# Router logits of a recurrent gate and mixture kernel: four column tiles of TensorE, and 8 transposes in place of 32

## The chip, the cores and the metric

One core of a Trainium2 chip runs the whole program in one launch. The metric is the device time of that launch in microseconds (us), lower is better. All arithmetic is in float32.

## The reference

The input x is 4096 tokens of 256 features. Layer 0 normalises x, passes it through a state-space convolution and multiplies the result by a gate. Layer 1 normalises again and combines attention over a few fixed offsets with a routed mixture of 32 experts. What matters here is the router of layer 1:

```python
xf = x.reshape(T, D)                        # T = 4096 tokens, D = 256
scores = jax.nn.softmax(xf @ Wg, axis=-1)   # Wg: 256 x 32 experts
weights, indices = jax.lax.top_k(scores, TOP_K)   # TOP_K = 4
...
for e in range(E):
    pos = jnp.nonzero(pair_expert == e, size=C, fill_value=P)[0]
    ...
```

The logits `xf @ Wg` are 4096 x 32 numbers. The kernel wants them with the tokens on the 128 partitions, so that VectorE (DVE) can take the four largest of the 32 in each row.

## The kernel before, in words

The kernel is a row of stages with a barrier of all engines between them. The engines' queues are written out by hand: each stage has one block of code for each engine, and semaphores order them. There is no scheduler, so the order in the code is the order on the engine.

Two stages matter.

`stage_mix0` (L873) ends layer 0. Its last part runs over 8 blocks (`NBK`) of 512 tokens. XN is the normalised block, XT the same with features on the partitions (each of the two feature halves `d` is 128 partitions; the columns are 32 groups `j` of 128 tokens, `XT[:, d, j, :]`). Token t lies at `XT[:, d, t % 32, t // 32]`, so a block of 512 consecutive tokens is 16 columns in each of the 32 groups (`block_columns`, L907). For block i:

- DVE scales two of the four chunks of 128 tokens (L1033), ScalarE (ACT) the other two (L952).
- TensorE (PE) turns the block by 8 transposes of 128x128 (L984), four into `tp[0]` and four into `tp[1]` ("half" 0 and 1).
- DVE copies half 0 to XT (L1038), ACT half 1 (L957).
- PE then multiplies: `logits(i - 1)` (L970), one block late, puts Wg (128 x 32, stationary) against 512 columns of XT, twice (d = 0, 1), and leaves 32 partitions x 512 columns in the bank `lgt`. A float32 matmul is two instructions, so the block is four MATMULs.
- DVE copies `lgt` to `LT` (L1014, `keep_logits`), one more block late.

The order on each engine around this is:

```python
# PE, L974 to L989
for i in range(NBK):
    transposes of block i        # half 0, then half 1
    if i: logits(i - 1)
logits(NBK - 1)
# DVE, L1030 to L1041
for i in range(NBK + 1):
    scale 2 chunks of block i; copy half 0 of block i - 1; if i >= 2: keep_logits(i - 2)
keep_logits(NBK - 1)
```

The transposes of block i wait for the copies of block i - 1 (`xt_taken`, L981), so the buffers `tp` are not doubled. When all is in LT, which is 32 partitions (experts) x 32 groups x 128 tokens, PE turns each group back by a transpose of 32x128 (L992): 32 of them, into the two banks `LG`, 32 columns each. Then comes the barrier (L914, and L88 and L89 between the layers). SyncE (SP) stores the normalised blocks to DRAM meanwhile (L927), and waits for their landing before the barrier.

`stage_projections_and_routing` (L1066) comes next. DVE reads LG: the 8 largest of each token (L1378), their places (L1381), then the routing tables, and later the difference of logits and maximum (L1423). PE makes the projections of 32 groups (L1198). No instruction of this stage starts before the barrier.

Of the kernel before, what the change touches and what calls it, by code (L numbers as in the profile page):

```python
# [11 lines left out]
ALU = mybir.AluOpType  # L12
# [3 lines left out]
P = 128  # L16
T, D = 4096, 256
# [5 lines left out]
NBK = NC // BC  # L23
# [6 lines left out]
NJ = T // P  # L30
NH, DH = 8, 32
NE, TOPK = 32, 4
# [12 lines left out]
SENT_EARLY = 27  # L45
CLEARS, CLEARS_FIRST, CLEARS_SECOND = SLOTS // 1024, 6, 9
NN = NG - 3


class Chain:  # L50
# [360 lines left out]
def stage_s4d_states(nc, d_skip, turns, EAA, EAB, CM, MB, MI2, ident, XN, Y, S, zero, xs_dram, v_dram, kp_dram):  # L411
# [3 lines left out]
    with Core(nc) as k:  # L415
# [44 lines left out]
        with nc.Block() as block:  # L460
# [208 lines left out]
            def _(sp):  # L669
# [4 lines left out]
                def store_taps(g):  # L674
                    sp.wait_ge(kt_taken, g + 1)
                    for q in range(2):
                        sp.dma_start(rows[q, g, :, :, 0:P], ktb[g % 2][q:q + 97:32, :, :]).then_inc(kp_stored[g % 2], 16)

                def load_table(g):
                    sp.wait_ge(kp_stored[g % 2], 32 * (g // 2) + 32)  # L680
                    if g >= 2:

                        sp.wait_ge(yt_ready, g - 1)
                    for i in range(2):
                        sp.dma_start(table[g % 2][:, i, :, :], toeplitz(kp_dram, g, i)).then_inc(loaded[g % 2], 16)
# [4 lines left out]
                for g in range(NG):  # L690
                    sp.wait_ge(v_ready, g + 1)
                    sp.dma_start(v_dram[g], V[g % 2][:].rearrange("p r h l -> p (r h l)")).then_inc(v_stored[g % 2], 16)
                    if g:
                        store_taps(g - 1)
                    if 0 <= g - 2 < NN:
                        load_table(g - 2)
# [8 lines left out]
def toeplitz(kp_dram, g, i):  # L705

    return bass.AP(kp_dram.tensor, (i * P + g * GH) * 2 * P, [[1, P], [2 * P, GH], [1, P]])


def stage_scan_and_outputs(nc, x, ln_w, ln_b, W4, S, XN, Yt, G0, X, ident, g0_dram, v_dram, kp_dram):  # L710
# [5 lines left out]
    XPARTS = 4  # L716
    NE_ = NG - NN
    with Core(nc) as k:
# [22 lines left out]
        with nc.Block() as block:  # L741

            @block.sync
            def _(sp):
                for n in range(NE_ + NG):
# [7 lines left out]
                    for i in range(2):  # L753
                        if n < NE_:
                            rows = toeplitz(kp_dram, NN + n, i)
                        else:
# [4 lines left out]
            def _(act):  # L761
# [9 lines left out]
                for g in range(NE_):  # L771
                    act.wait_ge(yt_ready, g + 1)
                    act.copy(Yt[:, NN + g, :, :], yt[g % 2][:]).then_inc(yt_taken, 1)
                for i, part in enumerate(parts):
# [9 lines left out]
            def _(pe):  # L784
                def near(n):
                    g = NN + n
                    pe.wait_ge(loaded[n % DEPTH], 32 * (n // DEPTH) + 32)
                    if n >= 2:
                        pe.wait_ge(yt_taken, n - 1)
                    for h in range(GH):  # L790
                        k0 = 32 * (h % 4)
                        for q in range(2):
                            last = pe.matmul(yt[n % 2][k0:k0 + NC, 2 * q + h // 4, :], XN4[:, :, q, g * GH + h],
                                             table[n % DEPTH][:, q, h, :], start=True, stop=True)
                    last.then_inc(yt_ready, 1)
# [49 lines left out]
            def _(ve):  # L845
# [9 lines left out]
                def gather(g):  # L855
                    ve.wait_ge(yv_ready, g + 1)
                    ve.wait_ge(yt_taken, max(0, g - NN + 1))
                    if g >= 2:
# [14 lines left out]
def stage_mix0(nc, X, w_qkv, w_gate, ws1, ws2, ws3, ident, XN, G0, Y, XT, WQKV, WS, LG, zero, xs_dram, x1_dram,  # L873
# [4 lines left out]
    with Core(nc) as k:  # L878
# [9 lines left out]
        tp = [k.ps(f"f_tp{b}", [P, D // P, 2 * P]) for b in range(2)]  # L888
        w_in, cleared = k.sem("f_w_in"), k.sem("f_cleared")
        WG = k.sb("f_wg", [P, D // P, NE])  # L890
        LT = k.sb("f_lt", [NE, NJ, P])
        lgt = [k.ps(f"f_lgt{b}", [NE, NJ, P // NBK]) for b in range(2)]
        lgt_ready, lgt_taken, lg_ready = k.sem("f_lgt_ready"), k.sem("f_lgt_taken"), k.sem("f_lg_ready")
        tp_ready, xt_taken = ([k.sem(f"f_{n}{b}") for b in range(2)] for n in ("tp_ready", "xt_taken"))

# [11 lines left out]
        def block_columns(i):  # L907

            return slice(i * P // NBK, (i + 1) * P // NBK)
# [4 lines left out]
        with nc.Block() as block:  # L914

            @block.sync
            def _(sp):
                sp.dma_start(WQKV[:], w_qkv.rearrange("(k p) n -> p k n", p=P)).then_inc(w_in, 16)
                sp.dma_start(WG[:], w_gate.rearrange("(k p) n -> p k n", p=P)).then_inc(w_in, 16)
                for dst, src in zip(WS, (ws1, ws3, ws2)):  # L920
                    sp.dma_start(dst[:], src.rearrange("(k p) n -> p k n", p=P)).then_inc(w_in, 16)
                sp.wait_ge(w_in, 16 * 5)
                clear_slots(sp, xs_dram, zero, cleared, CLEARS_SECOND, CLEARS)
                with sp.Fori(0, NBK) as i:
                    sp.wait_ge(xn1_ready, i + 1)
                    sp.wait_ge(xn1_scaled, i + 1)
                    sp.dma_start(dram_block(xn1_dram, i), block_of(XN, i)).then_inc(xn1_stored, 16)  # L927
                sp.wait_ge(xn1_stored, 16 * NBK)
                sp.wait_ge(cleared, 16 * (CLEARS - CLEARS_SECOND))
# [30 lines left out]
            @block.tensor  # L960
            def _(pe):
                def logits(i):
                    pe.wait_ge(w_in, 16 * 5)
                    for half in range(2):
                        pe.wait_ge(xt_taken[half], i + 1)
                    if i >= 2:

                        pe.wait_ge(lgt_taken, i - 1)
                    for d in range(D // P):
                        last = pe.matmul(lgt[i % 2][:], WG[:, d, :], XT[:, d, :, block_columns(i)],  # L970
                                         start=(d == 0), stop=(d == D // P - 1))
                    last.then_inc(lgt_ready, 1)

                for i in range(NBK):  # L974
                    for half in range(2):
                        if half == 0:
                            pe.wait_ge(xn1_ready, i + 1)
                        else:
                            pe.wait_ge(xn1_scaled, i + 1)
                        if i:  # L980
                            pe.wait_ge(xt_taken[half], i)  # L981
                        for d in range(D // P):
                            for u in range(2):
                                last = pe.transpose(tp[half][:, d, u * P:(u + 1) * P],  # L984
                                                    XN[:, BC * i + 2 * half + u, d * P:(d + 1) * P], ident[:])
                        last.then_inc(tp_ready[half], 1)
                    if i:
                        logits(i - 1)
                logits(NBK - 1)  # L989
                pe.wait_ge(lgt_taken, NBK)  # L990
                for j in range(NJ):
                    last = pe.transpose(LG[j // (NJ // 2)][:, j % (NJ // 2) * NE:(j % (NJ // 2) + 1) * NE], LT[:, j, :],  # L992
                                        ident[0:NE, 0:NE])
                last.then_inc(lg_ready, 1)
                pe.wait_ge(lg_ready, 1)

            @block.vector
            def _(ve):
# [13 lines left out]
                def keep_logits(i):  # L1012
                    ve.wait_ge(lgt_ready, i + 1)
                    ve.tensor_copy(LT[:, :, block_columns(i)], lgt[i % 2][:]).then_inc(lgt_taken, 1)  # L1014

# [50 lines left out]
def stage_projections_and_routing(nc, ident, XT, WQKV, LG, WS, conv_w, xn1_dram, z_dram, conv_dram, xs_dram, Q, K, V, KVB,  # L1066
# [13 lines left out]
    with Core(nc) as k:  # L1080
# [11 lines left out]
        SL, E = K[:, 6, :, :], K[:, 6, :, :]  # L1092
        M8, IF, W4 = K[:, 7, :, 0:8], K[:, 7, :, 8:16], K[:, 7, :, 16:16 + TOPK]
        I8 = K[:, 7, :, 24:32].bitcast(U32)
# [3 lines left out]
        ng, sa, ends, ex = k.sb("h_ng", [P, NE]), k.sb("h_sa", [P, NE]), k.sb("h_ends", [P, NE]), low[0][:, 0:NTL]  # L1098

        bank = LG + [k.ps(f"g_bank{n}", [P, 2 * D]) for n in range(2, 8)]  # L1100
        lg = [bank[n][:].rearrange("p (j e) -> p j e", e=NE) for n in range(2)]
        hp = [bank[m][:].rearrange("p (s t) -> p s t", s=2) for m in range(KD)]
        qvp = [bank[2 + b][:] for b in range(2)]
        kgp = [bank[2 + b][:, 0:D] for b in range(2)]
# [25 lines left out]
        with nc.Block() as block:  # L1130
# [226 lines left out]
            def _(ve):  # L1357
                link = Chain(ve, vl)

                def tt(o, a, b, op):  # L1360
                    link(ve.tensor_tensor(o, a, b, op))
# [10 lines left out]
                def by_expert(a):  # L1372
                    return a.rearrange("p (e j) -> p e j", j=NJ)

                for n in range(2):
                    own = range(n * NJ // 2, (n + 1) * NJ // 2)
                    for j in own:
                        ve.max(M8[:, j, :], lg[n][:, j % (NJ // 2), :])  # L1378
                    ve.drain()
                    for j in own:  # L1380
                        ve.max_index(I8[:, j, :], M8[:, j, :], lg[n][:, j % (NJ // 2), :])  # L1381
                ve.drain()
                link(ve.tensor_copy(IF[:], I8[:]))
                ve.wait_ge(const_ready, 1)
# [33 lines left out]
                ve.sem_inc(routed, 1)  # L1418

                top = M8[:, :, 0:1]  # L1420
                for n in range(2):
                    own = slice(n * NJ // 2, (n + 1) * NJ // 2)
                    link(ve.tensor_tensor(E[:, own, :], lg[n], top[:, own, :].to_broadcast([P, NJ // 2, NE]), ALU.subtract))  # L1423
                tt(W4, M8[:, :, 0:TOPK], top.to_broadcast([P, NJ, TOPK]), ALU.subtract)
                ve.sem_inc(shifted, 1)
                ve.sem_inc(lg_taken, 1)
# [86 lines left out]
                for h in range(NH):  # L1513
                    m, q = h // 4, slice(DH * (h % 4), DH * (h % 4) + DH)
# [673 lines left out]
```

## Time and profile before

| | |
|---|---|
| median of 3 runs | 1371.24 us (1370.63 to 1375.2) |
| the profiled execution's own time | 1365.34 us |
| its span, first to last instruction | 1363.6 us |
| mean granted TensorE clock | 0.904 of 2.4 GHz |
| busy, PE / PEld / DVE / ACT / POOL | 76% / 55% / 82% / 40% / 42% of the span |
| part of `stage_mix0` that works block by block | 380.9 to 409.4 us |
| first instructions of the next stage | 411.06 to 411.10 us |

PE is TensorE's matmul side, PEld its weight loads, POOL is GpSimd. "us" in a row is measured from the start of the span. A group's time of one is its duration from start to result; where instructions overlap, the distance of their starts is what one costs in a row of them. A wait that the profile puts to "issue" is one for which it shows no other engine.

### The profile page before, as it was taken

Reading aid. Unit: us, or ns where it says so; the run is one execution under the profiler, and the core shown is the slowest. Engines: PE = TensorE matmul, PEld = TensorE weight load, DVE = VectorE, ACT = ScalarE, POOL = GpSimd, SP = SyncE. Lnnn points to the kernel's source line nnn. Section 1 sums busy time; section 2 is a strip of 40 time slices with the busy share of each in tenths; the row PEclk is TensorE's granted clock in tenths of the full one; section 3 lists DMA queues with packets and bytes.
Section 4 is the critical chain, followed back from the end, with each engine's and each line's share of the span. In section 5 each row is a group of like instructions: output and inputs, shape, how many; then the busy total and the mean of one; then the engine's idle time right before and its main releaser. Section 6 shows DMA issues by size and latency. Waiting matters only on the chain. (4 is left out here: it accounts for less than half of the span.)

```text
span 1363.6 us, 23036 instructions
## 1 busy us (share of the span) xinstructions
PE 1030.3 (76%) x7312; PEld 751.0 (55%) x7312; DVE 1115.9 (82%) x1903; ACT 539.6 (40%) x1055; POOL 572.9 (42%) x431
## 2 busy tenths in 40 slices
PE   5647783156079988985698989898989998377776
PEld 4546673144034477873266657676767666265554
DVE  7889998976868789996988888888878888377776
ACT  4389992313445633331133233333333333133332
POOL 0100000291001577753463525253526353777775
PEclk9879997588588999998899999999999999699888
DMA  8448787856970245532376767776767775377774
GB/s 272 181 163 272 222 261 264 288 220 208 341 237 16 70 147 181 179 137 95 118 226 203 224 199 224 210 237 202 219 213 220 229 235 166 119 215 222 209 214 148
DMA packets 245975, 272.95 MB, mean 200 GB/s; under 512 B 22129, under 2 KB 229234, under 8 KB 242802
## 3 DMA queue, kind: packets, MB, share of 16 engines
q1 hardware_dynamic: 195810, 191.27, 45.3%
q10 hardware_dynamic: 37776, 46.80, 9.9%
q0 software_dynamic: 12288, 33.57, 7.9%
q8 instruction: 59, 0.97, 0.3%
q14 instruction: 42, 0.34, 0.1%
HBM read 170.63 MB, written 100.93 MB: 199 GB/s over the span
## 5 line engine op out<-in xcount | busy, mean ns | idle before, releaser
L1794 POOL TENSOR_TENSOR j_acc<-j_acc,j_pr 128x1024 f32<-128x1024 f32 x80 | 190.3, 2379 | 12.7 <-DVEq L1863 1.5
L1674 PEld LDWEIGHTS j_hp<-j_xT,j_wa 128*128 128x128 f32 x1280 | 154.8, 192 | 10.9 <-issue 6.1
L1674 PE MATMUL j_hp<-j_xT,j_wa 128*128 128x128 f32 x1280 | 156.2, 275 | 2.2 <-ACT j_xT L1735 1.3
L1947 POOL DMA_INDIRECT m_gt<-slots_out,GIDX x128 | 136.6, 1067 | 41.4 <-issue 38.7
L1174 POOL DMA_INDIRECT slots_in<-g_xr,SIDX x108 | 119.1, 1103 | 64.9 <-issue 64.3
L1794 POOL TENSOR_TENSOR j_acc<-j_pr 128x1024 f32<-128x1024 f32 x8 | 18.8, 2354 | 270.0 <-DVEq L1863 270.0
L1699 PE MATMUL j_slot<-V,SH 128*128 128x512 f32 x224 | 115.3, 636 | 21.2 <-DVE j_pr L1855 17.4
L1832 DVE TENSOR_REDUCE j_sc<-j_prod 128x32 f32<-128x1024 f32 x104 | 127.7, 1228 | 3.6
L1699 PE MATMUL j_slot<-K,SH 128*128 128x512 f32 x224 | 113.5, 623 | 22.6 <-DVE j_prod L1824 13.7
L1748 ACT COPY j_ob<-j_op 128x512 f32<-128x512 f32 x80 | 47.0, 587 | 159.3 <-PE j_op L1686 159.3
L839 POOL TENSOR_TENSOR e_shade<-G,e_lb 128x512 f32<-128x512 f32 x16 | 24.6, 1537 | 190.5 <-ACT G L776 189.3
L1824 DVE TENSOR_TENSOR j_prod<-Q,j_slot 128x512 f32<-128x512 f32 x112 | 72.6, 683 | 30.9 <-PE j_slot L1699 29.4
L1686 PE MATMUL j_op<-j_wb,j_gate 128*128 128x256 f32 x320 | 86.3, 392 | 12.6 <-DVE j_gate L1806 10.2
L1855 DVE TENSOR_TENSOR j_pr<-j_slot,j_far 128x512 f32<-128x512 f32 x112 | 74.1, 687 | 24.6 <-PE j_slot L1699 18.5
L2044 DVE SCALAR_TENSOR_TENSOR m_z<-m_gt,WK,m_z 128x256 f32<-128x256 f32 x128 | 61.5, 481 | 39.8 <-DMA m_gt<-slots_out,GIDX 39.8
L1686 PEld LDWEIGHTS j_op<-j_wb,j_gate 128*128 128x128 f32 x320 | 57.6, 192 | 57.6 <-DVE j_gate L1806 34.3
L1735 ACT COPY j_xT<-j_tp 128x512 f32<-128x512 f32 x80 | 46.9, 586 | 83.3 <-PE j_tp L1660 75.0
L607 PE MATMUL c_vtp<-ident,c_v 128*128 128x128 f32 x256 | 39.0, 309 | 49.7 <-DVE c_v L511 46.6
L1255 PE MATMUL LG<-XT,WS 128*128 128x256 f32 x256 | 62.8, 391 | 14.7 <-DVE g_th L1470 14.4
L1699 PEld LDWEIGHTS j_slot<-V,SH 128*128 128x128 f32 x224 | 40.9, 201 | 59.8 <-DVE j_pr L1855 29.2
L1699 PEld LDWEIGHTS j_slot<-K,SH 128*128 128x128 f32 x224 | 39.8, 199 | 60.0 <-issue 34.8
L1198 PE MATMUL g_bank<-WQKV,XT 128*128 128x512 f32 x128 | 62.6, 615 | 1.7 <-PEq L89 1.7
(306 smaller groups left out, 2445.3 us busy)
## 6 DMA issues: line engine op xcount, KB each, us to landing
j_wa<-in_L_ffn_W_dram SPq DMA_DIRECT2D x320, 128.0 KB, 2.2
slots_in<-zero SPq DMA_DIRECT2D x20, 1024.0 KB, 8.7
j_xs<-slots_in SPq DMA_DIRECT2D x80, 256.0 KB, 3.2
j_wb<-in_L_ffn_W_dram SPq DMA_DIRECT2D x160, 128.0 KB, 2.6
slots_out<-j_ob ACTq DMA_DIRECT2D x80, 256.0 KB, 3.0
v_powers<-c_v SPq DMA_DIRECT2D x16, 1024.0 KB, 4.0
e_table<-v_powers SPq DMA_DIRECT2D x32, 512.0 KB, 6.8
c_table<-padded_taps SPq DMA_DIRECT2D x26, 512.0 KB, 5.6
```

Source lines behind the costliest of these rows:

```text
L1174: pool.indirect_dma_start(xs_dram, bass.IndirectOffsetOnAxis(SIDX[:, j, n:n + 1], 0), xr[j % RING][:], None, bounds_check=SLOTS - 1, oob_i ...
L1198: last = pe.matmul(qvp[b].rearrange("p (s n) -> p s n", s=2), XT[:, d, j, :], WQKV[:, d, :].rearrange("p (s n) -> p s n", n=D)[:, 0:3:2, : ...
L1255: last = pe.matmul(hp[m][:, s, :], w[:, d, m * P:(m + 1) * P], XT[:, d, 2 * u:2 * u + 2, :], start=(d == 0), stop=(d == KD - 1))
L1674: last = pe.matmul(hp[b][:, i, own], WA[b][:, t, i, d, :], xT[b][:, d, own], start=(d == 0), stop=(d == KD - 1))
L1686: last = pe.matmul(op[:, t, :], gate[b][:, t * P:(t + 1) * P], WB[r][:, t, :], start=True, stop=True)
L1699: pe.matmul(slot[n % NSLOT][:], SH[:, SHIFTS[0] - (1 << i):SHIFTS[0] - (1 << i) + P], src[:, h, columns(hf), :], start=True, stop=True).th ...
L1794: pool.tensor_tensor(dst, first[:], PR[n % NPR][:], ALU.add).then_inc(folded, 1)
L1824: ve.tensor_tensor(prod[:, columns(hf), :], q[:, columns(hf), :], slot[n % NSLOT][:], ALU.mult).then_inc(taken, 1)
L1832: link(ve.tensor_reduce(SC[:, s, :], prod[:], AX_X, ALU.add))
L1855: ve.tensor_tensor(dst[:, columns(hf), :], slot[n % NSLOT][:], w[:, columns(hf), :], ALU.mult).then_inc(taken, 1)
L1947: pool.indirect_dma_start(gt[b][:, n, :], None, o_dram, bass.IndirectOffsetOnAxis(GIDX[:, j, n:n + 1], 0)).then_inc(got[b], 16)
L2044: return ve.scalar_tensor_tensor(z[:], gt[j % RING][:, n, :], WK[:, j, n:n + 1], z[:], ALU.mult, ALU.add)
```

## The change

The bank `lgt` is now used across all 128 partitions. Each of the two products of a block is made as four matmuls of 128 columns in place of one of 512. Matmul q takes the groups j = 8q to 8q + 7 and writes partitions 32q to 32q + 31, which are column tile q of the array. LT becomes 128 partitions (4 q x 32 experts) x 8 groups x 128 tokens, and 8 transposes of 128x128 bring it back. In LG the groups now lie in another order, bank n holding m // 4 = n for j = 8q + m, and the readers of LG index it accordingly.

```diff
+LQ = P // NE
...
-        LT = k.sb("f_lt", [NE, NJ, P])
-        lgt = [k.ps(f"f_lgt{b}", [NE, NJ, P // NBK]) for b in range(2)]
+        LT = k.sb("f_lt", [P, NJ // LQ, P])
+        lgt = [k.ps(f"f_lgt{b}", [P, NJ // LQ, P // NBK]) for b in range(2)]
...
                     for d in range(D // P):
-                        last = pe.matmul(lgt[i % 2][:], WG[:, d, :], XT[:, d, :, block_columns(i)],
-                                         start=(d == 0), stop=(d == D // P - 1))
+                        for q in range(LQ):
+                            js = slice(q * NJ // LQ, (q + 1) * NJ // LQ)
+                            last = pe.matmul(lgt[i % 2][q * NE:(q + 1) * NE, :, :], WG[:, d, :], XT[:, d, js, block_columns(i)],
+                                             start=(d == 0), stop=(d == D // P - 1))
...
-                for j in range(NJ):
-                    last = pe.transpose(LG[j // (NJ // 2)][:, j % (NJ // 2) * NE:(j % (NJ // 2) + 1) * NE], LT[:, j, :],
-                                        ident[0:NE, 0:NE])
+                for j in range(NJ // LQ):
+                    last = pe.transpose(LG[j // LQ][:, j % LQ * P:(j % LQ + 1) * P], LT[:, j, :], ident[:])
...
-        lg = [bank[n][:].rearrange("p (j e) -> p j e", e=NE) for n in range(2)]
+        lg = [bank[n][:].rearrange("p (j q e) -> p q j e", q=LQ, e=NE) for n in range(2)]
...
-                        ve.max(M8[:, j, :], lg[n][:, j % (NJ // 2), :])
+                        ve.max(M8[:, j, :], logits_of(j))
...
-                        ve.max_index(I8[:, j, :], M8[:, j, :], lg[n][:, j % (NJ // 2), :])
+                        ve.max_index(I8[:, j, :], M8[:, j, :], logits_of(j))
...
-                    link(ve.tensor_tensor(E[:, own, :], lg[n], top[:, own, :].to_broadcast([P, NJ // 2, NE]), ALU.subtract))
+                    link(ve.tensor_tensor(by_bank(E)[:, n], lg[n], by_bank(top)[:, n].to_broadcast([P, LQ, LQ, NE]),
+                                          ALU.subtract))
```

`keep_logits` (L1014) is written as before, and copies 128 x 128 in place of 32 x 512. The new lines lie up to 3 lower in `stage_mix0`.

PE at the last two blocks and the transposes back, before (f_tp is `tp`, f_lgt is `lgt`, f_lt is `LT`; each line counts the matmuls of the program):

```order
L984 MATMUL f_tp<-ident,X 128x128 x8
L970 MATMUL f_lgt<-XT,f_wg 32x512 x2
L984 MATMUL f_tp<-ident,X 128x128 x8
L970 MATMUL f_lgt<-XT,f_wg 32x512 x4
L992 MATMUL LG<-ident,f_lt 128x32 x32
```

and the same place with the change:

```order
L987 MATMUL f_tp<-ident,X 128x128 x8
L973 MATMUL f_lgt<-XT,f_wg 32x128 x8
L987 MATMUL f_tp<-ident,X 128x128 x8
L973 MATMUL f_lgt<-XT,f_wg 32x128 x16
L995 MATMUL LG<-ident,f_lt 128x128 x8
```

Nothing is moved past anything; each group of matmuls is replaced in its place, with the same columns in all for the logits (8 x 128 for 2 x 512).

DVE in one block of the loop, before:

```order
L1033 TENSOR_SCALAR X<-XN,f_mean,f_rstd 128x256 x2
L1038 COPY XT<-f_tp 128x2x8x32
L1014 COPY f_lt<-f_lgt 32x32x16
L1033 TENSOR_SCALAR X<-XN,f_mean,f_rstd 128x256 x2
L1038 COPY XT<-f_tp 128x2x8x32
```

and with the change:

```order
L1036 TENSOR_SCALAR X<-XN,f_mean,f_rstd 128x256 x2
L1041 COPY XT<-f_tp 128x2x8x32
L1017 COPY f_lt<-f_lgt 128x8x16
L1036 TENSOR_SCALAR X<-XN,f_mean,f_rstd 128x256 x2
L1041 COPY XT<-f_tp 128x2x8x32
```

The order is the same, and only the shape of the copy of the logits differs.

## Rows read from the trace of the kernel before

**Rows 1.** The page: busy time of each engine and its share of the span.

```profile
PE 1030.3 (76%) x7312; PEld 751.0 (55%) x7312; DVE 1115.9 (82%) x1903; ACT 539.6 (40%) x1055; POOL 572.9 (42%) x431
```

**Rows 2.** Timeline, PE, 384 to 411.5 us: start us, us, engine, line, instructions [idle before].

```profile
384.03 1.68 PE L984 MATMUL f_tp<-ident,X 128*128 128x128 f32 x8 [0.35 <-DVE XT L1038]
385.64 1.90 PE L970 MATMUL f_lgt<-XT,f_wg 128*32 128x512 f32 x4
387.47 1.09 PE L984 MATMUL f_tp<-ident,X 128*128 128x128 f32 x8
388.49 1.90 PE L970 MATMUL f_lgt<-XT,f_wg 128*32 128x512 f32 x4
...
401.76 1.09 PE L984 MATMUL f_tp<-ident,X 128*128 128x128 f32 x8
402.79 3.62 PE L970 MATMUL f_lgt<-XT,f_wg 128*32 128x512 f32 x8
407.18 2.21 PE L992 MATMUL LG<-ident,f_lt 32*128 32x32 f32 x32 [0.77 <-DVE f_lt L1014]
411.10 1.19 PE L1198 MATMUL g_bank<-WQKV,XT 128*128 128x512 f32 x1 [1.70 <-PEq L89]
```

**Rows 3.** Timeline, DVE, from 385 us, and its last copy of the loop.

```profile
385.15 1.03 DVE L1038 COPY XT<-f_tp 128x512 f32<-128x512 f32 x1 [0.71 <-PE f_tp L984]
...
390.44 0.68 DVE L1014 COPY f_lt<-f_lgt 32x512 f32<-32x512 f32 x1 [0.61 <-PE f_lgt L970]
391.04 0.72 DVE L1033 TENSOR_SCALAR X<-XN,f_mean,f_rstd 128x256 f32<-128x256 f32 x2
391.69 0.99 DVE L1038 COPY XT<-f_tp 128x512 f32<-128x512 f32 x1
...
406.45 0.68 DVE L1014 COPY f_lt<-f_lgt 32x512 f32<-32x512 f32 x1 [1.04 <-PE f_lgt L970]
```

**Rows 4.** Timeline, ACT, in the same loop.

```profile
388.60 1.01 ACT L957 COPY XT<-f_tp 128x512 f32<-128x512 f32 x1 [0.96 <-PE f_tp L984]
389.42 1.07 ACT L952 ACTIVATE X<-XN,f_shift,f_rstd 128x256 f32<-128x256 f32 x2
```

**Rows 5.** Column tiles at 128 to 131.6 us (PE groups, PE timeline), then the logits' weight loads.

```profile
L632 PE MATMUL c_bt<-c_vt,XN 128*32 128x128 f32 x32 | 1.5, 281 | 0.0
L654 PE MATMUL c_ytp<-c_table,XN 128*32 128x128 f32 x32 | 1.4, 276 | 0.0
...
130.27 1.13 PE L654 MATMUL c_ytp<-c_table,XN 128*32 128x128 f32 x26
...
L970 PEld LDWEIGHTS f_lgt<-XT,f_wg 128*32 128x32 f32 x32 | 2.9, 109 | 6.9 <-issue 6.9
```

**Rows 6.** DVE groups over the whole span that bound the new copy: busy us, mean ns.

```profile
L407 DVE COPY CM<-b_ctr 64x128 f32<-64x128 f32 x2 | 0.6, 276 | 0.1
...
L1033 DVE TENSOR_SCALAR X<-XN,f_mean,f_rstd 128x256 f32<-128x256 f32 x16 | 5.7, 398 | 0.2 <-DVE f_shift L1010 0.2
```

**Rows 7.** Stretches: PE, PEld, DVE, ACT, POOL busy, then PEclk, DMA share, GB/s.

```profile
381.70:385.20 3.50, 3.14 (x14) 2.61 (x15) 2.23 (x6) 2.73 (x6) 0.00 (x0) 0.50 1.04 346
385.40:409.10 23.70, 22.93 (x114) 10.08 (x112) 14.98 (x25) 11.73 (x18) 0.00 (x0) 1.00 0.57 190
409.30:411.10 1.80, 0.10 (x2) 0.03 (x1) 0.00 (x1) 0.04 (x1) 0.03 (x1) 0.50 0.00 0
411.10:415.90 4.80, 4.80 (x6) 2.15 (x7) 4.72 (x52) 2.17 (x4) 3.79 (x14) 0.50 0.40 112
416.10:421.00 4.90, 4.90 (x16) 2.28 (x15) 4.71 (x45) 2.40 (x8) 2.23 (x11) 1.00 0.00 0
...
385.00:404.00 19.00, 19.00 (x80) 8.12 (x80) 13.87 (x23) 12.13 (x19) 0.00 (x0) 0.99 0.73 243
```

**Rows 8.** Waits of SP's queue, 401 to 404 us, and of ACT, 411 to 476 us.

```profile
SPq L914 <- DMA xn<-X: 2.4, 1, 2.4
...
ACT Q L1290 <- PE g_bank L1198: 25.5, 31, 2.5
```

More of the change, by code:

```diff
@@ L1373, in by_expert, with logits_of @@
                     return a.rearrange("p (e j) -> p e j", j=NJ)
+                def logits_of(j):
+                    q, m = j // (NJ // LQ), j % (NJ // LQ)
+                    return lg[m // LQ][:, q, m % LQ, :]
                 for n in range(2):
@@ L1420, in _, with by_bank @@
                 top = M8[:, :, 0:1]
+                def by_bank(a):
+                    return a.rearrange("p (q n j) e -> p n q j e", q=LQ, n=2)
                 for n in range(2):
-                    own = slice(n * NJ // 2, (n + 1) * NJ // 2)
-                    link(ve.tensor_tensor(E[:, own, :], lg[n], top[:, own, :].to_broadcast([P, NJ // 2, NE]), ALU.subtract))
+                    link(ve.tensor_tensor(by_bank(E)[:, n], lg[n], by_bank(top)[:, n].to_broadcast([P, LQ, LQ, NE]),
+                                          ALU.subtract))
                 tt(W4, M8[:, :, 0:TOPK], top.to_broadcast([P, NJ, TOPK]), ALU.subtract)
```

## The prediction

> **What bounds the kernel now.** The page says that DVE is busy for 82% of the span and PE for 76% [rows 1]. That is a mean over stages with different limits, so it prices nothing here. I went on to the stage that the change is in, and read PE's timeline first, because all that is added or removed on PE is there [rows 2]. The reader is to see a steady beat. The transposes of a block start at 387.47 us, the logits at 388.49, and the transposes of the last block at 401.76, five blocks later. A block takes (401.76 - 387.47) / 5 = 2.86 us: 1.02 from transposes to logits, and 1.84 from logits to the next transposes. PE waits for nobody in it.
>
> Then I read the two other engines in the same beat. DVE copies the logits (start 390.44), scales (391.04), copies the turned half (391.69, for 1.0 us), and then waits 0.61 us for PE's logits [rows 3]. ACT waits 0.96 us for PE's transposes in each block [rows 4]. Both waits name PE, so in this loop PE is the bound, and what shortens PE's block pays until DVE or ACT becomes the bound.
>
> Last, who holds the barrier? SP's only late wait is for the store of the normalised block, 2.4 us from 401.2, so it is over by 403.6 [rows 8]. DVE's last copy starts at 406.45 [rows 3]. PE's transposes back end at 407.18 + 2.21 = 409.39, and the next stage starts at 411.10 [rows 2]. PE is last by more than 2 us, and the 1.7 us behind it are the barrier. Nothing of the next stage can start before it. So every us taken from here moves everything behind it forward.
>
> **The change, part by part.**
>
> *The logits on PE.* Before, eight MATMULs of 512 columns take 3.62 us, the last of them 0.59: (3.62 - 0.59) / 7 = 0.43 us each [rows 2]. A block has four, 1.73 us, and 0.11 us of the 1.84 are the gap behind. Now a block has 16 MATMULs of 128 columns. One after the other they would cost 0.108 each, 1.73 again. But they go to four column tiles, and the trace has that form elsewhere: the 128x32 products with outputs on four groups of 32 partitions. Their duration is 276 ns, and yet 26 of them fill only 1.13 us: (1.13 - 0.28) / 25 = 0.034 us from start to start [rows 5]. Three to four are under way at once. I take 16 x 0.034 = 0.54 us, and the gap of 0.11: 0.65 in place of 1.84. PE's block becomes 1.02 + 0.65 = 1.67 us.
>
> The changes between transposes and logits show as gaps: 388.49 - (387.47 + 8 x 0.108) = 0.16 us into the logits, 0.11 out of them [rows 2]. The product before already has 32 columns of weights, so I add no new gap. If it ran without column tiles until now and each change cost its gap a second time, PE's block would be 1.67 + 0.27 = 1.94 us; I keep that for the range. The Trainium skill, "TensorEngine Tiling (Array Packing)", Key Properties, says that a change of tiling mode drains the array, while a change of tile alone does not. By that rule the two gaps stay and the steps from tile to tile are free, which leaves the 1.67 us as they are.
>
> *The copy of the logits on DVE.* It goes from 32x512 to 128x128, a quarter of the elements for each partition. Near rows are 276 ns for a copy of 64x128 and 398 ns for 128x256 [rows 6]; I take 0.28 us in place of 0.68, and 0.40 as upper bound. Its start to the next start was 0.60 us, so it becomes 0.20.
>
> *The new beat.* Four limits, each from the starts in the rows. PE alone: 1.67. DVE alone: 0.20 + 0.65 + 1.00 = 1.85 [rows 3]. ACT alone: 0.82 + 1.07 = 1.89 [rows 4]. And a loop of two engines over two blocks: DVE's copy of a half ends; 0.1 later PE starts the next transposes; 1.02 + 0.54 + 0.24 later the logits behind them have ended; 0.04 later DVE copies them, and 1.85 after that start its second next copy of a half ends. That is 0.1 + 1.80 + 0.04 + 1.85 = 3.79 us for two blocks, 1.90 each. So three engines are nearly level. With small waits between them I take 1.95 us (bounds 1.89 and 2.2). What is late next is thus DVE and ACT, the copies out of the transposes.
>
> The first block that gains is the third. Its transposes need the copy that ends at 385.15 + 1.03 = 386.18 [rows 3], and PE is free at 385.64 + 0.65 = 386.29. They start at 386.3 in place of 387.47. Five blocks on, those of the last start at 386.3 + 5 x 1.95 = 396.05, **5.7 us earlier** than 401.76.
>
> *The tail.* Before, from there to the end: 409.39 - 401.76 = 7.63 us. Now: the 8 transposes take 1.09; ACT's copy ends 1.0 later, at 2.13; the last logits start at 2.23 and end after 0.54 + 0.24, at 3.01; DVE copies from 3.05 to 3.33; then the transposes back. The 32 old ones took 2.21 us, 0.06 apart. Eight of 128x128 took 1.09 with the same columns and identity [rows 2], at the same full clock, and that is the price of the new ones: 3.4 to 4.5. So 7.63 becomes 4.5, **3.1 us less**.
>
> *The store of the blocks.* It runs beside the loop and could become the last. From 385 to 404 us the queues moved 19 us x 243 GB/s = 4.6 MB. At the 346 GB/s that they reached just before, this takes 13.3 us, to 398.4 [rows 7]. PE would now end at 396.05 + 4.5 = 400.5. The stores stay hidden, with 2 us to spare.
>
> *The next stage.* The 64 look-ups and maxima read 32 logits of a token in one piece as before, and the two subtractions have the same 512 elements, in steps. I cost both at nothing. The weights of the 8 new transposes are loaded under matmuls, as those of the old were.
>
> The sum is 5.7 + 3.1 = **8.8 us**. Against the profiled execution's own 1365.34 us that gives 1356.5. The median shown is 5.9 us above that execution, a difference that the change doesn't touch, so I put the sum on the median: 1371.24 - 8.8 = **1362.4 us**. A measurement of this kernel can tell about 0.3%, 4.1 us, from no change.
>
> *One unknown in either direction: TensorE's clock behind the barrier.* The clock is at its full level, 2.4 GHz, in the loop, and at 1.2 GHz just after the transposes back and in the first 4.8 us of the next stage [rows 7]. There ACT waits 25.5 us in all for PE's projections [rows 8], so PE's speed is the stage's speed, and 4.8 us at half clock cost 2.4. With another load before it, this stretch can vanish or double: 2.4 us less or more.
>
> **The rivals.**
>
> *The tiles don't run at once* (each matmul starts when the one before has streamed). PE's block stays 2.86 us, DVE's shorter copy only makes its wait of 0.61 us longer, and what is left is the tail: 1.1 us from the transposes and 0.4 from the last copy. 1371.2 - 1.5 = 1369.7 us. For it: nothing in the trace shows tiles whose matmuls come in pairs on one tile. Against: the 26 MATMULs in 1.13 us, in fours on a tile [rows 5]. Chance 0.08.
>
> *The clock falls in the loop.* PE streams fewer columns for each us, and the half level could come back. Then PE's block is about 1.9 + 1.1 + 0.2 = 3.2 us, 0.3 more than now for five blocks (1.5 lost), and the tail about 7, some 0.6 gained. About 1372 us, with 2 either way. For it: the clock fell at the end of the stage [rows 7], with 32-column transposes running. Against: the clock rose early in the loop, with nothing but transposes on PE [rows 2, 7]. Chance 0.07.
>
> *Weights and matmuls take turns, and it becomes slower.* If a load of weights cannot start while the matmul before it runs, each of the 16 costs 0.276 + 0.109 = 0.385 us [rows 5], a block's logits 6.2 us in place of 1.73, and eight blocks 35 us: about 1405. It decides from the point at which one matmul of a tile costs more than 0.12 us, since 128 of them then eat the 1.5 us of the tail. For it: the change makes four times as many loads. Against: rows 5 again, where loads and matmuls of that shape are only 0.034 us apart. The Trainium skill, "TensorE: Matmul & The Clock Gate", The mechanism, says that a load overlaps running matmuls only where the row group differs, and here all use all rows. By that rule the time would be this rival's; the trace speaks against it. Chance 0.03.
>
> **How the numbers follow.** The forecast has 0.82. Its own range: a beat of 1.89 or 2.2 gives 0.3 less or 1.3 more, the clock 2.4 either way, and the runs of the same kernel lie up to some us apart, so 1358 to 1367.5. To leave out no more than 2 in 10 I reach to the first rival: 1358 to 1369.8. Faster takes 0.80 of the forecast's 0.82. Same takes 0.02 of it, the first rival's 0.08 and 0.06 of the second: 0.16. Slower takes 0.01 of the second and the third: 0.04.
>
> **What would show each step.** In PE's timeline: 16 MATMULs of the logits in some 0.8 us from the first start to the last end, transposes 1.9 to 2.0 us apart from block to block, 8 transposes back in 1.1 us, and the next stage at about 402.3. In DVE's: the logits' copy near 0.28 us. ACT's idle time before L957 nearly gone. Wrong would be: logits of a block over 1.7 us, a granted clock of 0.50 in the loop, or a barrier that waits for SP.

## The result, and the profile after

The changed kernel takes 1360.11 us (median of 10 runs, 1357.11 to 1366.78) against 1370.93 us for the kernel before (10 runs, 1361.73 to 1375.2). The ratio is 0.9934 with a 95% interval of 0.9911 to 0.9957, so the change is worth 9.0 us (5.9 to 12.2); the two medians lie 10.8 us apart. The forecast was a median of 1362.4 us, in a range of 1358 to 1369.8. The profiled execution of the changed kernel has a span of 1357.5 us.

PE's timeline in the loop and to the next stage, where the changed kernel's lines are L987 for the transposes, L973 for the logits and L995 for the transposes back (columns as in [rows 2]):

```profile
384.70 1.84 PE L987 MATMUL f_tp<-ident,X 128*128 128x128 f32 x8 [0.35 <-DVE XT L1040]
386.47 0.64 PE L973 MATMUL f_lgt<-XT,f_wg 128*32 128x128 f32 x16
387.04 1.34 PE L987 MATMUL f_tp<-ident,X 128*128 128x128 f32 x8
...
391.04 1.06 PE L987 MATMUL f_tp<-ident,X 128*128 128x128 f32 x8 [0.20 <-DVE XT L1040]
392.03 0.65 PE L973 MATMUL f_lgt<-XT,f_wg 128*32 128x128 f32 x16
392.93 1.06 PE L987 MATMUL f_tp<-ident,X 128*128 128x128 f32 x8 [0.25 <-DVE XT L1040]
...
396.66 1.06 PE L987 MATMUL f_tp<-ident,X 128*128 128x128 f32 x8 [0.25 <-DVE XT L1040]
397.65 0.64 PE L973 MATMUL f_lgt<-XT,f_wg 128*32 128x128 f32 x16
399.02 0.64 PE L973 MATMUL f_lgt<-XT,f_wg 128*32 128x128 f32 x16 [0.73 <-ACT XT L958]
400.07 1.09 PE L995 MATMUL LG<-ident,f_lt 128*128 128x128 f32 x8 [0.40 <-DVE f_lt L1016]
403.04 1.74 PE L1200 MATMUL g_bank<-WQKV,XT 128*128 128x512 f32 x2 [1.88 <-PEq L90]
```

Three things are to be seen against [rows 2]. The logits of a block take 0.64 us where they took 1.90. From the fourth block on, PE waits 0.20 to 0.25 us for DVE's copy before a block's transposes. And the 8 transposes back take 1.09 us where the 32 took 2.21.

DVE in the same beat, to be held against [rows 3]:

```profile
390.91 0.29 DVE L1016 COPY f_lt<-f_lgt 128x128 f32<-128x128 f32 x1
391.12 0.73 DVE L1035 TENSOR_SCALAR X<-XN,f_mean,f_rstd 128x256 f32<-128x256 f32 x2
391.76 1.02 DVE L1040 COPY XT<-f_tp 128x512 f32<-128x512 f32 x1
392.75 0.29 DVE L1016 COPY f_lt<-f_lgt 128x128 f32<-128x128 f32 x1
```

DVE's wait of 0.61 us is gone, and a block takes 392.75 - 390.91 = 1.84 us.

SP's waits at the end of the stage ([rows 8] before; us in total, times, longest):

```profile
SPq L915 <- DMA xn<-X: 3.6, 1, 3.6
```

The stretches behind the barrier, which answer to the later ones of [rows 7] (PEclk is the third number from the end):

```profile
402.00:404.00 2.00, 0.96 (x2) 0.57 (x3) 0.96 (x10) 1.00 (x1) 0.80 (x4) 0.84 0.04 8
404.00:407.00 3.00, 3.00 (x5) 1.10 (x5) 2.92 (x35) 0.76 (x3) 2.51 (x9) 0.54 0.62 180
407.00:410.00 3.00, 3.00 (x10) 1.41 (x9) 2.92 (x33) 1.65 (x6) 1.78 (x9) 1.00 0.00 0
```

SP waits 3.6 us for the store where it waited 2.4, and the clock is at half in most of 404 to 407.

The stage starts at another moment in each execution, so I compare lengths. From the first transposes of the loop to the first projection I call the stage: 411.10 - 381.71 = 29.39 us before, 403.04 - 382.39 = 20.65 us after. The stage became 8.7 us shorter, the whole span only 6.1. The other 2.6 us were lost again in parts of the program that the change doesn't touch, which took longer in this execution: 0.7 ahead of the loop, 0.4 between the first projection and the first gather (L1947, L1957) of the last stage, and 1.6 in that last stage.

### The profile page after: what moved, and what is told of

It is laid out like the page before. It is cut to its first block and busy times, and to the rows that moved or that the text cites. A ratio compares the mean times of both kernels' runs of the same rounds, so it can differ in the third digit from the quotient of the medians.

```text
span 1357.5 us, 23180 instructions
## 1 busy us (share of the span) xinstructions
PE 1024.8 (75%) x7384; PEld 753.6 (56%) x7384; DVE 1110.2 (82%) x1903; ACT 539.6 (40%) x1055; POOL 575.2 (42%) x431
## 5 line engine op out<-in xcount | busy, mean ns | idle before, releaser
L1957 POOL DMA_INDIRECT m_gt<-slots_out,GIDX x128 | 138.4, 1081 | 41.3 <-issue 38.7
L1804 POOL TENSOR_TENSOR j_acc<-j_pr 128x1024 f32<-128x1024 f32 x8 | 18.8, 2352 | 271.4 <-DVEq L1873 271.4
L1709 PE MATMUL j_slot<-K,SH 128*128 128x512 f32 x224 | 118.2, 645 | 20.5 <-DVE j_prod L1834 11.7
L1834 DVE TENSOR_TENSOR j_prod<-Q,j_slot 128x512 f32<-128x512 f32 x112 | 72.7, 683 | 30.9 <-PE j_slot L1709 29.4
L1257 PE MATMUL LG<-XT,WS 128*128 128x256 f32 x256 | 63.4, 393 | 14.8 <-DVE g_th L1480 14.4
L608 PEld LDWEIGHTS c_vtp<-ident,c_v 128*128 128x128 f32 x256 | 33.5, 162 | 54.7 <-DVE c_v L512 47.0
```

The costliest lines, as they stand in the source:

```text
L608: last = pe.transpose(vtp[:, n % 3, m % 4, :], V[g % 2][:, m // GH, m % GH, :], ident[:])
L1257: last = pe.matmul(hp[m][:, s, :], w[:, d, m * P:(m + 1) * P], XT[:, d, 2 * u:2 * u + 2, :], start=(d == 0), stop=(d == KD - 1))
L1709: pe.matmul(slot[n % NSLOT][:], SH[:, SHIFTS[0] - (1 << i):SHIFTS[0] - (1 << i) + P], src[:, h, columns(hf), :], start=True, stop=True).th ...
L1804: pool.tensor_tensor(dst, first[:], PR[n % NPR][:], ALU.add).then_inc(folded, 1)
L1834: ve.tensor_tensor(prod[:, columns(hf), :], q[:, columns(hf), :], slot[n % NSLOT][:], ALU.mult).then_inc(taken, 1)
L1957: pool.indirect_dma_start(gt[b][:, n, :], None, o_dram, bass.IndirectOffsetOnAxis(GIDX[:, j, n:n + 1], 0)).then_inc(got[b], 16)
```

## The experiments

One execution of this kernel tells less than its stage does. In the 14 traces of this study, one for each kernel, the last stage, which no kernel here changes, took 178.3 to 188.3 us, and the part from the first projection to it, in which only the reading of the logits differs, 766.6 to 774.0 us. So the experiments are read from the stage in their traces; only two were timed in rounds. The table is worked out from starts in PE's timelines. The beat is the mean of the last two distances from one block's transposes to the next; the start is the time from the first to the third block's transposes; the tail is from the last block's transposes to the first projection.

| kernel | start | beat | tail | stage |
|---|---|---|---|---|
| before | 5.76 | 2.86 | 9.34 | 29.4 |
| the change | 4.65 | 1.87 | 6.38 | 20.7 |
| x1_one_tile | 6.70 | 2.89 | 9.36 | 30.5 |
| x2_two_tiles | 5.20 | 2.12 | 6.90 | 22.8 |
| x3_copy_twice | 4.64 | 1.96 | 6.58 | 21.4 |
| x4_tile_by_tile | 4.82 | 1.89 | 6.43 | 21.0 |
| x5_short_copy | 6.99 | 2.86 | 8.89 | 30.2 |
| x6_eight_turns | 6.88 | 2.86 | 8.22 | 29.4 |
| x7_logits_twice | 6.01 | 2.08 | 6.67 | 23.2 |
| x8_pool_share | 5.61 | 2.40 | 7.15 | 24.0 |
| y1_before_warm | 7.19 | 2.86 | 9.29 | 30.8 |
| y2_after_warm | 4.38 | 1.87 | 6.39 | 20.7 |
| y3_two_pairs | 4.24 | 1.82 | 6.82 | 19.8 |
| y4_warm_pairs | 2.89 | 1.82 | 7.55 | 19.7 |

**x1: four short matmuls on one tile.**

```diff
-                    for d in range(D // P):
-                        last = pe.matmul(lgt[i % 2][:], WG[:, d, :], XT[:, d, :, block_columns(i)],
-                                         start=(d == 0), stop=(d == D // P - 1))
+                    for q in range(4):
+                        js = slice(8 * q, 8 * q + 8)
+                        for d in range(D // P):
+                            last = pe.matmul(lgt[i % 2][:, js, :], WG[:, d, :], XT[:, d, js, block_columns(i)],
+                                             start=(d == 0), stop=(d == D // P - 1))
```

> The kernel before, with each 512-column product cut into four of 128 columns, all in the same 32 partitions of the bank (one column tile). Read from the trace: the beat (start of one block's transposes to the next, mean of the last five) and the stage time from the first transposes to the first projection. Before: 2.86 and 29.4 us; with the change: 1.87 and 20.7. Theory (tiles running at once make the gain, not the shorter matmuls): 16 MATMULs 0.108 us apart, beat 2.86, stage 29.4. Rival (shorter matmuls alone flow better): beat below 2.6, stage below 28.

A block in its PE timeline:

```profile
392.15 1.93 PE L972 MATMUL f_lgt<-XT,f_wg 128*32 128x128 f32 x16
```

The 16 MATMULs are (1.93 - 0.27) / 15 = 0.11 us apart, and the beat is 2.89. In the changed kernel the same 16 are (0.64 - 0.27) / 15 = 0.025 us apart in the mean. (0.27 us is how long one MATMUL takes.) Its trace shows them starting four at a time, within 0.02 us, and one such four 0.11 us after the other. So four tiles do in 0.11 us what one tile does in 0.44. The gain is the tiles running at once, and not the shorter matmul. The stage of 30.5 missed the expected 29.4 by a start of 6.70 us for 5.76; the section on the prediction comes back to it. This kernel's one time was 1361.55 us beside 1369.26 for the kernel before, and the traces show why that proves nothing: in its execution the last stage took 178.3 us, the shortest of the 14, against 185.6 in the trace of before.

**x2: two tiles.** `LQ = 2`, products of 256 columns on 64 partitions, 16 transposes back.

> The change with two column tiles of 256 tokens in place of four of 128, and 16 transposes back of 64x128. Theory (PE's time falls with the tiles at once, until DVE and ACT are the bound at about 1.87): logits of a block 4 x 0.215 = 0.86 us, PE's block 1.00 + 0.86 + 0.11 = 1.97, DVE's about 1.98 with a copy near 0.41, so a beat of 2.0 to 2.1; stage 29.4 - 1.0 - 5 x 0.8 - 2.5 = 21.9 us. Rival (two tiles don't run at once, only four do): beat 2.86, stage about 28.

```profile
390.37 1.06 PE L975 MATMUL f_lgt<-XT,f_wg 128*32 128x256 f32 x8
```

The logits take 1.06 us, between 1.90 with one tile and 0.64 with four, and the beat is 2.12. Two tiles run at once. The stage was 0.9 us over the expectation: the start gained 0.6 in place of 1.0, and the five beats behind it 3.6 in place of 4.0. The tail of 6.90 was as expected.

**x3: DVE copies the logits twice.**

```diff
...
+                    ve.tensor_copy(SCR[:, i, :], lgt[i % 2][:].rearrange("p j t -> p (j t)"))
                     ve.tensor_copy(LT[:, :, block_columns(i)], lgt[i % 2][:]).then_inc(lgt_taken, 1)
```

> The change, and DVE copies each block's logits a second time into a spare tile (0.29 us, 0.21 from start to start). Theory (DVE is at its bound now, beat 1.87): beat 1.87 + 0.21 = 2.08, stage 20.7 + 7 x 0.21 = 22.1 us. Rival (ACT or PE sets the beat and DVE has room): beat stays 1.87 to 1.92, stage within 0.5 of 20.7.

Both expectations missed. Two blocks of its DVE timeline:

```profile
393.92 0.29 DVE L1017 COPY f_scr<-f_lgt 128x128 f32<-128x128 f32 x1
394.13 0.28 DVE L1018 COPY f_lt<-f_lgt 128x128 f32<-128x128 f32 x1
394.32 0.73 DVE L1037 TENSOR_SCALAR X<-XN,f_mean,f_rstd 128x256 f32<-128x256 f32 x2
394.97 1.01 DVE L1042 COPY XT<-f_tp 128x512 f32<-128x512 f32 x1
395.82 0.28 DVE L1017 COPY f_scr<-f_lgt 128x128 f32<-128x128 f32 x1
```

The copy added 0.20 us on DVE and the beat rose by 0.09. And behind the big copy the next one starts after 0.85 us, not after 1.0, when it need not wait. So DVE's own work in a block of the changed kernel is 0.20 + 0.64 + 0.85 = 1.69 us, below its beat. My theory that DVE was at its bound fell. What fits is the loop of PE and DVE over two blocks, which the prediction had as its fourth limit: copy of a half ends, 0.14 later the transposes start, 1.65 later the logits behind them have ended, 0.06 later DVE copies them (0.21), scales (0.64) and copies (1.02). That is 3.72 us for two blocks, 1.86 each, and 1.87 was measured. With the second copy it is 3.91, or 1.96: measured 1.96.

**x4: tile by tile.** The loops over d and q swapped.

> The change with the loops over d and q swapped: all four MATMULs of one column tile follow each other, then those of the next. Theory (PE starts matmuls of different tiles out of order): logits of a block still 0.6 to 0.7 us, beat 1.87, stage 20.7. Rival (they start in order, so the next tile waits until the tile before has started its fourth): about 0.33 us for each tile, 1.4 us for a block, PE's block 2.4 to 2.5 and beat the same, stage about 24.5.

```profile
390.40 0.67 PE L973 MATMUL f_lgt<-XT,f_wg 128*32 128x128 f32 x16
```

The theory held: 0.67 us, though four MATMULs of one tile now follow each other in the program. If starts had kept the order of the program, each tile would have taken 0.33 us before the next. In the trace they come four at a time here too, within 0.04 us.

**x5: the kernel before with a short copy.**

```diff
-                    ve.tensor_copy(LT[:, :, block_columns(i)], lgt[i % 2][:]).then_inc(lgt_taken, 1)
+                    ve.tensor_copy(LT[:, 0:8, block_columns(i)], lgt[i % 2][:, 0:8, :]).then_inc(lgt_taken, 1)
...
```

> The kernel before, whose DVE copy of the logits takes only 8 of the 32 groups (32x128 elements), the transposes back reading these 8 four times; three quarters of the logits are left out. Theory (PE alone is the bound before, the copy is hidden in DVE's wait): beat stays 2.86, only the last copy's 0.40 us are saved, stage 29.0 us. Rival (the DVE copy is part of the beat): beat 2.86 - 0.4 = 2.46, stage 26.5.

The beat stayed at 2.86, and the tail fell by 0.45 us. The copy alone is worth that and no more. The stage of 30.2 missed the expected 29.0 through its start of 6.99 us.

**x6: the kernel before with 8 transposes back.**

```diff
-                for j in range(NJ):
-                    last = pe.transpose(LG[j // (NJ // 2)][:, j % (NJ // 2) * NE:(j % (NJ // 2) + 1) * NE], LT[:, j, :],
-                                        ident[0:NE, 0:NE])
+                for j in range(8):
+                    last = pe.transpose(LG[j // 4][:, j % 4 * P:(j % 4 + 1) * P], XN[:, j, 0:P], ident[:])
```

> The kernel before with 8 transposes of 128x128 in place of the 32, reading normalised tokens in place of the logits; the logits are left out. Theory: the loop is unchanged, transposes 1.09 us in place of 2.21, stage 29.4 - 1.1 = 28.3 us. Rival (the clock falls while they run, or the 128-column writes are slower): 2.0 us, stage 29.2.

```profile
408.85 1.09 PE L992 MATMUL LG<-ident,X 128*128 128x128 f32 x8 [0.77 <-DVE f_lt L1013]
```

1.09 us, and the tail is 1.12 shorter. The stage as a whole did not show it, 29.4 where 28.3 was expected, since its start took 1.1 us longer.

**x7: the logits twice on PE.** `range(2 * D // P)` with `d % 2`.

> The change with each block's logits computed twice on PE (32 MATMULs). Theory (PE and DVE are coupled through the late copy of the logits, so PE's added 0.44 us shows by half once its slack is gone): PE alone 1.00 + 0.87 + 0.11 = 1.98, the loop of two blocks 0.1 + 1.00 + 0.87 + 0.25 + 0.04 + 1.86 = 4.1, so a beat of 2.0 to 2.1, stage about 22.2. Rival (PE has more than 0.44 us to spare): beat 1.87, stage 21.1 from the last block alone.

The beat is 2.08. The stage of 23.2 is 1.0 over the expectation; its start took 6.01 us, where that of the change took 4.65. The loop of two blocks gives 0.14 + 1.00 + 1.08 + 0.06 + 0.21 + 0.64 + 1.02 = 4.15, or 2.07 each. So 0.44 us more on PE cost 0.21, about half, as 0.20 us more on DVE did in x3. In x2 the same sum, with 1.06 for the logits and 0.34 for the copy's step, gives 4.26, or 2.13, and 2.12 was measured.

**x8: GpSimd scales two chunks of four.**

```diff
...
+            @block.gpsimd
+            def _(pool):
+                pool.wait_ge(scale_ready, 2)
+                for i in range(NBK):
+                    for c in range(i * BC + 1, i * BC + 3):
+                        pool.tensor_scalar(XN[:, c, :], Y[:, c, :], mean[:, c:c + 1], rstd[:, c:c + 1],
+                                           ALU.subtract, ALU.mult).then_inc(pooled, 1)
...
```

> The change, and GpSimd, idle in this stage, scales two of the four chunks of a block, so that DVE and ACT scale one each. Theory (DVE and ACT set the beat, then the store of the blocks holds the barrier): DVE 1.53, ACT 1.4, PE 1.6, the coupled loop 1.68: beat 1.7, PE done 1.0 us earlier, but the store was only 0.7 us ahead of PE, so the stage loses 0.7 us, to 19.9. Whole kernel 0.1% faster, same by any measurement. Rival (GpSimd needs over 0.9 us for a chunk and slows DVE beside it): beat 2.0 or more, stage 21.5 or more.

GpSimd's instruction (count, then duration ns min/median/max):

```profile
L968 POOL TENSOR_SCALAR X<-XN,f_mean,f_rstd x16: 1211/1215/1340, 379.7 to 397.9; 128x256 f32<-128x256 f32 x16
```

and among the waits, who waited for it:

```profile
PEld f_tp L999 <- POOL X L968: 3.2, 5, 0.8
```

The rival held in its first half. A chunk takes GpSimd 1.2 us, and two are 2.4, which is the beat. DVE was not slowed beside it: a chunk took it 0.40 to 0.41 us in the steady beat, as before. The kernel ran at 1364.15 us, ratio to the kernel before 0.9973 (0.9951 to 0.9995).

**y1 and y2: PE is given work before the loop**, so that its clock might be at its full level there, in the kernel before and in the changed one. The table and the labels call it warming.

```diff
+                pe.wait_ge(w_in, 16 * 5)
+                pe.wait_ge(x1_ready, 7)
+                for n in range(4):
+                    pe.matmul(tp[0][:].rearrange("p d t -> p (d t)"), WQKV[:, 0, 0:P], WQKV[:, 0, 0:2 * D], start=True, stop=True)
```

> The kernel before, with four spare 512-column matmuls (8 MATMULs) on PE before the loop, from the seventh block of x1 on, so that the clock is at its full level when the first transposes start. Theory (the two starts at half clock cost the kernel before more than the changed one, so the gain of the change depends on when the clock rises): from the first to the third transposes 2 x 2.86 = 5.7 us at most where other runs had 5.8 to 7.0, beat 2.86, stage 29.2 us or less. Rival (the start is bound by DVE and ACT, the clock doesn't matter): no difference beyond 0.2 us between this and the kernel before.

> The changed kernel with the same four spare matmuls before the loop. Theory: first to third transposes about 4.0 us in place of 4.65 to 5.6, then the beat of 1.87, stage 20.0 us; the difference to the kernel before with the same warming is 9.2 us. The store of the blocks must end for the barrier too and ended 0.6 us before PE, so not more than 0.6 us of the gain can show.

Stretches of y1 (PEclk is the third number from the end):

```profile
378.00:380.00 2.00, 0.69 (x2) 0.00 (x0) 1.48 (x7) 0.23 (x1) 0.00 (x0) 1.00 1.04 344
380.00:382.00 2.00, 0.78 (x4) 0.79 (x5) 1.62 (x6) 1.63 (x4) 0.00 (x0) 0.73 1.04 346
382.00:384.00 2.00, 1.65 (x9) 1.28 (x8) 1.57 (x3) 1.22 (x2) 0.00 (x0) 0.50 1.04 344
```

The warming did not do what it was for, and no expectation held: y1 has a start of 7.19 us and a stage of 30.8 where 5.7 and 29.2 at most were expected, y2 4.38 and 20.7 where 4.0 and 20.0 were. The spare matmuls ended 2.5 us before the first transposes in y1, and 3.0 us in y2. In y1 the clock had risen to its full level and was at half again while the transposes ran. In y2 it was full until 384 and 0.50 from 384 to 386. So y1 cannot test its theory against its rival. What it adds is that the start of the old loop takes still longer, 7.2 us, when the logits of its first block run at half clock: 3.04 us in y1 for the 1.90 of [rows 2].

**y3: the transpose buffers doubled.** `tp[half][i % 2]`, and the wait for `xt_taken` one block later.

> The changed kernel with the two transpose buffers doubled, so that the transposes of a block no longer wait for the copies of the block before. Theory (the beat of 1.87 is the loop of PE and DVE over two blocks: 0.14 + 1.65 + 0.06 + 0.21 + 0.64 + 1.02 = 3.72 us; without it ACT alone remains, 0.82 + 0.49 + 0.49 = 1.80): beat 1.78 to 1.82, stage 20.2 where the clock rises as in the changed kernel's profile. Rival (DVE itself is at its bound): beat stays 1.85 to 1.87.

The beat is 1.82, so the loop of PE and DVE was what held it, and ACT, which now shows no wait between its instructions, is next. The stage is 19.8 us, 0.4 less than expected, with a start of 4.24. PE finished its last transposes back at 400.26 us and SP's wait for the store ended at 401.0. The barrier now waits for the store.

**y4: both.**

> The changed kernel with both, the warming and the doubled transpose buffers. Theory: beat 1.8, PE done 1.2 us earlier, but the store of the blocks is then last and holds the barrier: stage 20.0 us, 9.4 less than before. Whole kernel 0.7% faster than before, as the change alone within what can be told. Rival (the store moves forward with the blocks): stage 19.4 us.

The end of its stage on PE:

```profile
398.41 1.09 PE L999 MATMUL LG<-ident,f_lt 128*128 128x128 f32 x8 [0.40 <-DVE f_lt L1020]
402.50 1.19 PE L1204 MATMUL g_bank<-WQKV,XT 128*128 128x512 f32 x1 [3.00 <-PEq L90]
```

and among SP's waits:

```profile
SPq L915 <- DMA xn<-X: 5.0, 1, 5.0
```

Here the clock was at its full level from before the first transposes on, and the start is 2.89 us in place of 4.65. PE ends 398.41 + 1.09 - 382.83 = 16.7 us after the first transposes, against 18.8 in the changed kernel. Of these 2.1 us the stage shows 1.0, because SP's wait for the store ends at 401.0 and the barrier waits for it. The stage of 19.7 lies between the theory's 20.0 and the rival's 19.4. What the rival was about did not happen: SP's wait ended 18.1 us after the first transposes here, 18.2 in y3 and 18.0 in the changed kernel, so the store did not move forward with the blocks. y4 takes 1357.29 us (6 runs, 1355.96 to 1358.46), ratio to the kernel before 0.9919 (0.9888 to 0.9951). It is the fastest measured here, but not clearly faster than the change alone, whose interval overlaps.

## Why the prediction was right

The sum was 8.8 us, the measured gain 9.0, and 8.7 in the stage of the two traces. That the numbers agree to 0.2 us is in part luck: the interval of the gain is 6.3 us wide, and terms below were off by more.

**The bound.** PE alone was the bound before: x5 takes 0.40 us from DVE in each block and the beat doesn't move.

**The logits on PE.** Forecast 16 MATMULs 0.034 us apart; measured 0.025. No run shows why the row that I took the price from [rows 5] is slower. A block's logits took 0.64 us with the end of the last, where I had 0.78. The mechanism is shown by x1, x2 and x4.

**The mode change.** The transposes to the logits still take 1.00 us (391.04 to 392.03 on PE), 0.13 of it a gap. No second gap came. That agrees with the rule cited from the Trainium skill, "TensorEngine Tiling (Array Packing)", Key Properties. The 1.94 us that I kept for the range were not needed.

**The copy.** 0.292 us, forecast 0.28. The two subtractions on LG took 692 ns each, as before.

**The beat.** The four limits were 1.67, 1.85, 1.89 and 1.90, and I took 1.95 for small waits. Measured 1.87 at the end of the loop, and (396.66 - 387.04) / 5 = 1.92 over the five beats that I priced. The fourth limit, the loop over two blocks, is the right one (x3, x7, y3). Two of the others were too high. DVE alone is 1.69 (x3), and ACT alone 1.82 (y3), because both engines start the next instruction before the one before has ended. The 0.05 was spent elsewhere: the first beat of the gain took 2.16, and the last transposes came 5.8 us earlier in the stage (20.05 to 14.27 after the first), forecast 5.7.

**The tail.** From the last block's transposes to PE's end 7.63 became 401.16 - 396.66 = 4.50 us, forecast 4.5. Two of its parts were measured alone: 1.12 for the transposes (x6), 0.45 for the last copy (x5). The other 1.6 us, the faster logits of the last blocks and the waits around them, were not. The barrier itself took 1.88 in place of 1.70.

**The store.** I gave it 2 us to spare; it had 0.6. SP was through at 400.6 and PE at 401.2. This step of the prediction failed, and it was not the rate that failed. The stage starts 0.7 us later in this trace, so my 385.0 to 398.4 us are 385.7 to 399.1 here:

```profile
385.70:399.00 13.30, 11.40 (x165) 8.29 (x165) 11.91 (x24) 11.94 (x19) 0.00 (x0) 0.98 1.01 337
399.00:400.40 1.40, 0.98 (x19) 0.73 (x20) 0.29 (x1) 0.00 (x0) 0.00 (x0) 1.00 0.05 19
```

The queues moved 337 GB/s until 399.0, where I had 346. What I left out is the end. For 1.4 us more they moved 19 GB/s, a share of 0.05 of the queues' time, and only then did SP's wait end. What is slow in this end no run shows. It stayed hidden, but y3 and y4 run into it.

**The next stage's clock.** The half level came again, from 0.3 us behind the first projection until 3.7 behind it; before, it lasted until 4.9 behind it. My 2.4 us either way were too much. In x2, x8 and y2 the clock was full from 402 to 410 us, and the last projection of the stage (L1198 before, L1200 in the changed kernel) started 63.3 us after the first, against 63.4 in the changed kernel and 64.1 before. So the half level cost less than 1 us here, and my reading of ACT's 25.5 us of waits, that PE's speed is this stage's speed, is not borne out. From the first projection to the last stage the trace of after takes 0.4 us longer than that of before.

**The start of the loop.** I let it save 1.17 us, from one trace in which the clock rose at 385.3, early in the loop [rows 7]. The two traces give 5.76 - 4.65 = 1.11. But the four other kernels with the loop of before (x1, x5, x6, y1) needed 6.7 to 7.2 us there, while those with four tiles and the old buffers needed 4.4 to 4.8 (the change, x3, x4, y2; not x7, which does the logits twice). In the mean that is 6.7 against 4.6, a gain of 2.1 us. With 2.1 in its place the stage's gain would be 9.7 us. The measured 9.0 us has an interval that holds both.

The difference goes with the moment at which the clock rises, read from stretches of 0.2 us and counted from the first transposes:

| kernel | clock rises, us | start, us |
|---|---|---|
| before | 3.57 | 5.76 |
| x1_one_tile | 5.53 | 6.70 |
| x6_eight_turns | 5.92 | 6.88 |
| x5_short_copy | 6.15 | 6.99 |
| y1_before_warm | 6.55 | 7.19 |
| the change | 3.89 | 4.65 |
| x3_copy_twice | 3.84 | 4.64 |
| x4_tile_by_tile | 4.28 | 4.82 |

In the loop of before, the start becomes (7.19 - 5.76) / (6.55 - 3.57) = 0.48 us longer for each us by which the clock rises later. So the term of 1.17 was right for the early rise of the trace that it came from, and too small for the executions with a late one. Whether the old loop itself makes the late rise more frequent, or it was chance in these single executions, is open. y4, at full clock throughout, has the shortest start, 2.89 us, but it has the doubled buffers too (y3: 4.24).

**The rivals.** Tiles in turn: ruled out by x1 and the 0.025 us. The clock falling in the loop: it was granted at 0.97 in the mean from 385.4 to 400 us. (It did fall in the loop of y2, behind the spare matmuls.) Weights and matmuls taking turns: PE's loads of the logits are 109 ns long in the changed kernel and its MATMULs 0.025 apart, so this mechanism is not at work. The sentence on row groups in the Trainium skill, "TensorE: Matmul & The Clock Gate", The mechanism, does not hold for these loads.

## What to carry to other kernels

The products with 32 columns of weights, made as four column tiles, ran four times as fast as on one tile (x1 against the change). The four tiles also spread the result over all partitions, and so shorten the copy and the transposes behind it. Price the beat behind such a gain as a loop through the engines over as many blocks as the buffers hold, not only engine by engine: added work on either side then cost half here (x3, x7). And when one loop gets shorter, ask what else the barrier waits for: here the store was 0.6 us away.

## What the runs showed of the hardware that I had not expected

- Float32 products of 128 columns start 0.11 us apart on one tile (x1). On four column tiles four of them start within 0.02 us, and the next four 0.11 us later. The 16 more of x7 took 0.44 us: a factor of 4 from the tiles alone.
- The order of tiles in the program hardly matters: tile by tile 0.67 us, by turns 0.64 (x4).
- After a 1.01 us copy from PSUM, DVE's next copy starts 0.85 us after its start when it waits for nothing (x3).
- In y1 TensorE's clock was at its full level from 378 to 380 us and at half from 382 to 384; in between PE had no work for 2.5 us. In y2 and y4 it stayed full through 3.0 and 2.9 us without work.
- The stores' last 1.4 us moved 19 GB/s, behind 337 until then (the change).
- The last stage, which no edit touches, took 178.3 to 188.3 us in the 14 executions. A single time says nothing of a change of this size.
